# Two cross-attention layers and a resampler on one core: the unrolled slots of the attention stage put into hardware loops

## What was changed

Six Python loops become hardware loops (`Fori`), each on the engine that runs it: the loop over the two layers on GpSimd, TensorE, ScalarE and VectorE; the loop over the first 24 slots behind the layer's first (three turns of eight slots) on TensorE, ScalarE and VectorE; the loop over the weight pairs of a layer on GpSimd; and the loop of the weight loads on SyncE. The slot before and the eight slots behind the loop stay written out, once for both layers. Unit numbers, semaphore values and some addresses (`bass.ds(2 * m, 2)` and the like) are then worked out from registers. The order of the work on each engine and the buffers are the same.

```diff
                 slot(L, L * UNITS, 0, L * HP, None, False)
-                for i in range(UNITS // OLD - 1):
+                with e.Fori(0, UNITS // OLD - 1) as i:
                     for u in range(OLD):
                         slot(L, L * UNITS + i * OLD + u + 1, u + 1, L * HP + i * 2 + (u + 1) // G, i * 2 + u // G, False)
                 i = UNITS // OLD - 1
@@ sync
-                    for i in range(1, SETS // 2):
+                    with e.Fori(1, SETS // 2) as i:
                         for a in range(2):
@@ gpsimd
-                    for L in range(NL):
+                    with e.Fori(0, NL) as L:
                         norm_lo(e, norm, L, G - 1)
                         split(L * HP + 1, 1)
-                        for i in range(HP // 2 - 1):
+                        with e.Fori(0, HP // 2 - 1) as i:
                             for a in range(2):
                                 split(L * HP + i * 2 + 2 + a, a)
```

## The program it belongs to

```python
h = _layer_norm(x, ln_scale, ln_offset)
qh = (h @ wq + bq).reshape(b, q_len, H, K)
kh = (ctx @ wk + bk).reshape(b, t, H, K)
vh = (ctx @ wv + bv).reshape(b, t, H, K)
kh = concatenate([kh, bias_k]); vh = concatenate([vh, bias_v])     # one more key
weights = softmax(einsum('bqhk,bthk->bhqt', qh, kh) / sqrt(K))
x = x + einsum('bhqt,bthk->bqhk', weights, vh).reshape(b, q_len, H * K) @ wo + bo
```

## Baseline

| | |
|---|---|
| time, median of 3 | 1486.69 us (1486.25 to 1490.1) |
| the profiled execution | 1486.25 us, span 1484.5 us |
| instructions in the profile | 28453 |
| busy: TensorE matmul / weight load | 1415.8 us (95%) / 1267.4 us (85%) |
| busy: VectorE / ScalarE / GpSimd | 895.1 (60%) / 626.4 (42%) / 340.5 us (23%) |
| mean granted TensorE clock | 0.976 of full speed |
| DMA queue of the instructions (q8) | 76 packets, 1.25 MB |

### One profiled run, no edit

The page is one execution under the profiler, slowest core; times in us unless marked ns, Lnnn a source line. Parts: engine busy times, 40 slices in busy tenths (PEclk is TensorE's granted clock), DMA queues, the critical chain, the costliest instruction groups (busy, mean ns, idle before and its releaser), DMA issues. The chain is left out here.

```text
span 1484.5 us, 28453 instructions
## 1 busy us (share of the span) xinstructions
PE 1415.8 (95%) x11575; PEld 1267.4 (85%) x11575; DVE 895.1 (60%) x1929; ACT 626.4 (42%) x1053; POOL 340.5 (23%) x322
## 2 busy tenths in 40 slices
PE   4999999999999899999999999997998989997898
PEld 3899999999998679999999999985887888887787
DVE  6566756666666656666757666664513477776322
ACT  4534334343433543434334343443423346665521
POOL 4201101101001111101101101021753035554654
PEclk8999999999999989999999999997999999998899
DMA  5000000000000000000000000000000000001000
GB/s 173 30 29 2 29 20 11 30 1 30 29 1 30 1 29 2 29 30 1 29 11 20 30 1 30 29 1 3 25 0 8 1 1 1 0 0 61 4 29 28
DMA packets 28984, 30.26 MB, mean 20 GB/s; under 512 B 651, under 2 KB 28883, under 8 KB 28883
## 3 DMA queue, kind: packets, MB, share of 16 engines
q1 hardware_dynamic: 28658, 28.72, 6.0%
q10 hardware_dynamic: 226, 0.10, 0.0%
HBM read 26.72 MB, written 2.10 MB: 19 GB/s over the span
## 5 line engine op out<-in xcount | busy, mean ns | idle before, releaser
L296 POOL TENSOR_TENSOR WLO<-W,WHI 128x512 fp32r<-128x512 f32 x68 | 85.1, 1283 | 770.3 <-DVE WHI L623 770.3
L168 PE MATMUL bank<-SRC_HI,WHI 128*128 128x512 f32 (+1 forms) x576 | 230.3, 400 | 4.0 <-PEq L256 4.0
L169 PE MATMUL bank<-SRC_LO,WHI 128*128 128x512 f32 (+1 forms) x576 | 229.3, 398 | 0.0
L170 PE MATMUL bank<-SRC_HI,WLO 128*128 128x512 f32 (+1 forms) x576 | 229.0, 398 | 0.0
L570 DVE STREAM_TRANSPOSE PRT<-PR 32x256 f32<-32x256 f32 x512 | 223.4, 436 | 8.4
L591 DVE TENSOR_TENSOR CLO<-bank,CHI 128x512 fp32r<-128x512 f32 x128 | 88.1, 691 | 141.7 <-ACT CHI L502 141.5
L478 ACT ACTIVATE QT<-bank,PB 128x512 f32<-128x512 f32 x128 | 88.3, 690 | 189.6 <-PE bank L170 189.5
L168 PE MATMUL bank<-WHI,CHI 128*128 128x256 f32 x512 | 154.6, 302 | 0.0
L168 PE MATMUL bank<-WHI,SRC_HI 128*128 128x256 f32 x512 | 149.4, 292 | 0.0
L170 PE MATMUL bank<-WHI,CLO 128*128 128x256 f32 x512 | 145.1, 283 | 0.0
L169 PE MATMUL bank<-WLO,CHI 128*128 128x256 f32 x512 | 145.1, 283 | 0.0
(11 more groups left out here) (182 smaller groups left out, 2973.4 us busy)
## 6 DMA issues: line engine op xcount, KB each, us to landing
W<-in_wall SPq DMA_DIRECT2D x18, 1024.0 KB, 5.5
V<-in_ctx SPq DMA_DIRECT2D x4, 512.0 KB, 5.3
X<-in_x SPq DMA_DIRECT2D x4, 512.0 KB, 6.4
mlp_w<-in_w SPq DMA_DIRECT2D x2, 1024.0 KB, 8.8
out<-X SPq DMA_DIRECT2D x4, 512.0 KB, 2.9
W<-in_qw SPq DMA_DIRECT2D x1, 256.0 KB, 4.0
W<-in_kw SPq DMA_DIRECT2D x1, 256.0 KB, 4.2
W<-in_vw SPq DMA_DIRECT2D x1, 256.0 KB, 5.0
```

The source lines that it names most:

```text
L168: e.matmul(dst, a_hi, b_hi, start=start, stop=False, **kw)
L169: e.matmul(dst, a_hi, b_lo, start=False, stop=False, **kw)
L170: return e.matmul(dst, a_lo, b_hi, start=False, stop=stop, **kw)
L296: i = e.tensor_tensor(WLO[a][:, j, :, :], W[a][:, j, :, :], WHI[a][:, j, :, :].bitcast(F32), ALU.subtract)
```

## On the chip

New time over old: 1.016, so slower.

The changed kernel took 1511.26 us (median of 4 runs, 1509.4 to 1513.85), against 1487.53 us (4 runs, 1486.25 to 1490.1) for the kernel before: 1.016 times the time, 95% interval 1.0142 to 1.0177. It is 23.7 us slower. The forecast had the direction, but 1511.3 us lies above its range.

What follows compares the result with a forecast made beforehand. The prediction took TensorE to bound the kernel where the change acts. It added 1.5 us of register work and 8.5 us of jumps to 1486.7 us, giving 1496.7 us, with a range of 1487.5 to 1510 us.

Steps and rivals of the forecast that it cites:

- TensorE is the bound: In the slots: TensorE has next to no idle time, 14.38 us a slot, about 920 us for 64 slots.
- The jumps' targets are no longer at hand: TensorE's slot and layer loops: 5 backward branches over about 1,900 instructions, against 480 in the MLP loop, find targets gone.
- The price of a jump, 1.7 us with the clock: At TensorE's backward branches in the slot and layer loops: 1.7 us a jump, clock included, 8.5 us in all.
- The fetch itself: At each of TensorE's backward jumps: TensorE stops for about 1 to 3 us, less than 4.01 us at a block's start.
- The clock: After a jump's stop: slower matmuls for a while, 0.63 instead of 0.40 us seen earlier; included in 1.7 us a jump.
- Register work for the waits: In the slots: register operations mostly hidden behind issued matmuls, 0 to 0.05 us a slot, 0 to 3 us, likeliest 1.5.
- The way to the other side: TensorE's 8 branches cost 208 ns each, 1.7 us, waits nothing: 1488.4 us, within 0.3%; chance of same 0.29.

## Review

### Why the direction was right and the size wrong

The main cause of the 23.7 us: TensorE's five jumps back reach for code that the engine no longer holds, so each fetches instructions by DMA and stops the one engine that bounds the kernel; and four of the five come 1.7 us after SyncE issues a 1 MB weight load, which then fills the DMA engines. With TensorE's two loops written out again, and all other hardware loops kept, the kernel took 1488.19 us against 1487.78 before (ratio 1.0005, 0.9995 to 1.0014). With all loops kept and only the weight loads started some 20 us (one to two slots) later, away from the jumps, it took 1499.78 us instead of 1511.26: about half of the loss is the collision and what it costs in clock.

- **TensorE is the bound, so what stops it counts in full: right.** The exponentials of the two traces lag apart in five steps, one at each jump back, 23.6 us together, and by less than 0.3 us between them.
- **The jumps' targets are no longer at hand: right.** Five jumps back had been counted, and five steps are there. With one matmul of each high-low triple left out in the slots, so that the body has about 1,540 matmul and weight-load instructions instead of 1,920, the slot loop's branch took 0.22 us instead of 5.4 us. The limit lies between those two lengths (waits and register operations come on top).
- **The price of a jump, 1.7 us with the clock: this term failed.** It was set at 1.7 us for each of the five, 8.5 us together. Measured were 5.3, 6.2, 5.3 and 5.5 us for the slot loop's, and 1.3 us for the layer loop's. Three things make it up; the forecast had the first about right, left out the second and sized the third too small:
  - The fetch itself. With no weight load beside it, a branch takes 3.3 to 3.7 us. TensorE's sequencer, which takes the branch, is about 2 us ahead of the matmuls, so 1.5 to 2.0 us of it show as a stop. That part alone fits the 1 to 3 us that the forecast gave.
  - The collision. SyncE issues the weight load at 160.86 us, when TensorE has done its last product with the unrounded weights in that buffer, and TensorE's sequencer reaches the branch at 162.6, because the loop's body ends with the slot that has this product. The instruction packet is served at about 165.5 us instead of 1 us after the branch began. The branch becomes 5.4 us and the stop 3.6 to 3.7 us. Both facts could be read beforehand: the trace before has this load at 160.78 us, and the kernel has the product in the slot that ends the body.
  - The clock. Behind a stop of 3.67 us matmuls of 512 columns took 0.63 instead of 0.40 us for a while, a granted clock of 0.63 over 4.31 us, which is 1.6 us lost; at the second jump 0.54 over 5.96 us, 2.7 us lost. Of the slot loop's 22.3 us, 14.6 are stops and the other 7.7 are nearly all clock (the four stretches at the lower clock lose 7.5). With the load moved, the stops were 1.5 to 2.0 us, 6.9 in all, and the clock fell behind one of the four only; the four steps summed to 9.1 us, and with 1.2 us for the layer loop's jump all five cost 10.4 us, near the 8.5 us of the forecast. What made the forecast miss is thus mainly the collision, with the deeper loss of clock behind the longer stops. So of the 13.2 us that the slots gained, 7.7 came from shorter stops and 5.5 from the clock; the median time fell by 11.5 us.
- **Register work for the waits: right that it is small, and it was less than the 1.5 us allowed.** The kernel executes 1009 more instructions, VectorE's margin ahead of the products with v was not used up (in the slot of the rows before it was 0.81 us and is 0.69 us now: the transposes end at 313.66, the products start at 314.35 us), and the slots between the jumps are as long as before. With every loop but TensorE's two in hardware, the last exponential came 0.2 us earlier than before.
- **The way to the other side, branches of 208 ns as in the loops that existed: it did not come, and its condition is now known.** The bodies with about 1,540 and 1,150 instructions have just that branch, 0.22 us, nested as they are.

The Trainium skill, in "Runtime: NRT & Kernel Launch", section Instruction fetch mechanics, gives TensorE an instruction memory of 128 KiB or 2048 instructions, refilled in blocks of 16 KiB (256 instructions), and says that a taken branch to a target outside the current window of two such blocks waits for a DMA fetch. The runs agree on the fetch, on a size near 2048 (a body of 1,920 matmul and weight-load instructions plus the waits was not held, one of 1,540 was) and on the blocks (1.25 MB in 76 packets). They do not agree on a window of two blocks for TensorE: the jump back over about 1,540 instructions, an estimated six blocks by the page's figure, took 0.22 us and fetched nothing, and here the measurement decides. That the fetch can stand behind the kernel's own loads is shown here by the run with the load moved.

Open is how the 3.4 us of a branch with a fetch are made up: the packet is served about 1 us after the branch begins, and the branch ends some 2.3 us behind that. It is not known either why the clock stayed low longer behind the second jump than behind the others, nor why, with the load moved, it fell behind a stop of 1.81 us and not behind one of 1.97 us. In the profiled executions a further 2.3 us lie behind the slots. A like difference stands in the profile with TensorE's loops written out (span 1486.8 us, slots 0.2 us ahead), whose median does not differ from before, so it was not put down to the jumps. The profiled execution of the kernel before is the quickest of its four (1486.25 us), and in the 22 us behind the slots it has a granted clock of 0.94, against 0.89 in the changed kernel and 0.87 with TensorE's loops written out; that is likely to be part of it.

### What to carry to other kernels

Before a loop is rolled up on the engine that bounds the kernel, count the instructions of its body on that engine: where an existing loop shows a branch of 0.2 us, a longer body may cost 3.4 us at each turn, and loops on the other engines may cost nothing at all. Then look at what the DMA engines do at the moment of the jump; a large load that is released by the last work of the body meets the instruction fetch there, and a load with time to spare can be moved by a slot (the one issued at 160.86 us was first read at 234.67 us). On the engines with few instructions the loops were free here (1488.19 us against 1487.78); only the body of the bounding engine had to be kept short or written out.

### What the runs showed of the hardware

- A branch on TensorE's queue took 0.22 us with the target held, 3.3 to 3.7 us with a fetch, and 5.4 us with the fetch behind a 1 MB load. On ScalarE and VectorE the jumps took 0.05 to 0.07 us.
- Less work took more time: with two of the three products left out the kernel took 1415.09 us, with one left out 1364.26 us (one run each). TensorE had become so short that it stopped in each slot until VectorE's transposes were done, and its clock was lower. Its waits and one slot, with only high times high kept (the profile names no releaser, but the products start 0.1 us behind the end of the transposes):

```profile
PE bank L389 <- issue: 283.2, 64, 4.7
```

```profile
307.16 3.58 DVE L574 STREAM_TRANSPOSE PRT<-PR 32x256 f32<-32x256 f32 x8
...
310.84 3.33 PE L389 MATMUL bank<-PRT,V 128*128 128x128 f32 x16 [4.71 <-issue]
```

  From 200 to 400 us the granted clock is 0.87 there, and the 16 products that took 3.33 us took 1.95 us in the kernel before. With two products it is 1.00 over the same stretch. Each slot has TensorE wait for VectorE's transposes and VectorE for TensorE's products, so it is likely that what TensorE loses by the clock makes the slots longer; no run tells that apart.
